# Re-laying fills, weight splits and high-half copies in a two-layer attention kernel

### What does this kernel compute?

```
# layer 0
x = xattn(LN1(x), LN1(x)) + x         # "self":  20 heads of 64, 256 keys
x = xattn(LN2(x), ctx) + x            # "cross": 20 heads of 64, ctx is 256 x 96
x = geglu(LN3(x)) + x                 # "ff": 160 -> 2*640 -> 160
# layer 1, 8 heads of 20, NCA = 4
hs     = mha(x Wq, enc Wk, enc Wv)    # "enc":  256 queries, 252 keys
ca_hs1 = mha(ca_q1, x, x)             # "ca":   96 distinct queries, 256 keys
ca_hs2 = mha(ca_hs1 Wq, ca Wk_ca, ca Wv_ca)   # "cq2, s2, p2T, c2T": 4 keys
out    = (hs + ca_hs2) Wout + b_out + x       # "c2w, final"
```

### Which lines change?

Six things, all of order:

- ScalarE, in every slot: the high-half copies of queries and keys (`QK_NAMES`) stand ahead of the early `pT` copies; other takes stay behind them.
- First two periods: the high split of the value weights goes from the end of slot 1 to the start of slot 2; the splits of the second layer-0 query weights (`wq20`, `wq21`) and of the feed-forward weights (`wf10`, `wf11`), and the load `lf1`, go to later slots; the query and key fills of batch 1 start one slot later.
- Third period, the slots of `ca` and `enc`: another order of fills, `s2` leaves them.
- Fourth period: steps of the small attention of the earlier batches take other slots.
- Last period: `cq1T` of batch 6 is filled in a slot of `enc`, not at the end of `cross`, and `v2_2` is filled one slot earlier.
- `final`: the product with `woutp` is issued ahead of the wait for `c2w`.

```diff
--- before.py
+++ after.py
@@ -60,14 +60,15 @@
     ("enc", -2, ["ctx+0 v2+1", "qk2+1 qk3+1 sum2-1 var2-1", "v3+1 v4+1 rows2-1 pt+0", "keyT-1 ln2T-1 res2-1"]),
 ]
 FIRST = [
-    ("self", 0, ["qk2+0 v0+0 wk1+0", "qk3+0 v1+0 res0+0 wk1r+0 wv1+0", "qk4+0 ctx+0 wv1r+0", "qk5+0 - wctx0+0 wv1m+0", "qk6+0 v2+0 stats0+1 wctx1+0",
-                 "qk7+0 v3+0 var0+1 lq2+0", "qk8+0 qk9+0 rows0+1", "v4+0 ln0T+1 res0+1 wq20+0", "qk0+1 v0+1", "qk1+1 v1+1 wq21+0"]),
+    ("self", 0, ["qk2+0 v0+0 wk1+0", "qk3+0 v1+0 res0+0 wk1r+0", "qk4+0 ctx+0 wv1+0 wv1r+0", "qk5+0 - wctx0+0 wv1m+0",
+                 "qk6+0 v2+0 stats0+1 wctx1+0", "qk7+0 v3+0 var0+1 lq2+0", "qk8+0 qk9+0 rows0+1", "v4+0 ln0T+1 res0+1",
+                 "- v0+1 low0+1", "qk0+1 v1+1"]),
 ]
 SECOND = [
-    ("self", 0, ["qk2+0 v2+0 lf1-1", "qk3+0 v3+0 sum1-1", "qk4+0 v4+0 var1-1", "qk5+0 - rows1-1 wf10-1", "qk6+0 ln1T-1 res1-1",
-                 "qk7+0 v2_0-1 low1-1 wf11-1", "qk8+0 qk9+0", "k2_0-1 v2_1-1 stats0+1 wsmall-1", "q2_0-1 v2_2-1 var0+1",
-                 "k2_1-1 v2_3-1 rows0+1"]),
-    ("cross", -1, ["q2_1-1 ln0T+1 res0+1", "q2_2-1 v2_4-1 low0+1 sum1+0", "k2_2-1 - var1+0", "q2_3-1 v0+1", "k2_3-1 -",
+    ("self", 0, ["qk1+0 v2+0 wq20-1", "qk2+0 v3+0 sum1-1", "qk3+0 v4+0 var1-1 wq21-1", "qk4+0 - rows1-1 lf1-1", "qk5+0 ln1T-1 res1-1",
+                 "qk6+0 v2_0-1 low1-1", "qk7+0 qk8+0 wf10-1", "qk9+0 k2_0-1 stats0+1 wsmall-1", "q2_0-1 v2_1-1 var0+1 wf11-1",
+                 "k2_1-1 v2_2-1 rows0+1"]),
+    ("cross", -1, ["q2_1-1 ln0T+1 res0+1", "q2_2-1 v2_3-1 low0+1 sum1+0", "k2_2-1 v2_4-1 var1+0", "q2_3-1 v0+1", "k2_3-1 -",
                    "q2_4-1 v1+1 rows1+0", "k2_4-1 cq1T-1 res1+0", "ln1T+0 v2+1", "qk0+1 ctx+0 low1+0", "qk1+1 v3+1"]),
 ]
 THIRD = [
@@ -76,14 +77,15 @@
     ("cross", -1, ["k2_1-1 q2_1-1", "q2_2-1 ff3-2 sum1+0", "k2_2-1 ff4-2 var1+0", "q2_3-1 v2_2-1", "k2_3-1 v2_3-1",
                    "q2_4-1 y2-2 rows1+0", "k2_4-1 v2_4-1 res1+0 stats0+1", "ln1T+0 x3T-2 var0+1 outres-2", "keyT-2 v2p-2 low1+0 rows0+1",
                    "q2T-2 ln0T+1 res0+1"]),
-    ("ca", -2, ["- blocks-2 low0+1", "qk0+1 v0+1 sum2-1", "qk1+1 v1+1 var2-1", "qk2+1 v2+1 rows2-1"]),
-    ("enc", -2, ["ctx+0 v3+1", "ln2T-1 cq1T-1 res2-1", "qk3+1 cq2-2 low2-1", "s2-2 keyT-1"]),
+    ("ca", -2, ["- blocks-2 low0+1", "qk0+1 - sum2-1", "qk1+1 v0+1 var2-1", "qk2+1 v1+1"]),
+    ("enc", -2, ["qk3+1 v2+1", "v3+1 cq1T-1 rows2-1", "ln2T-1 cq2-2 res2-1", "ctx+0 keyT-1 low2-1"]),
 ]
 FOURTH = [
-    ("self", 0, ["v4+0 qk4+0 s2exp-3 pt+0", "qk5+0 ff0-2 s2norm-3"] + STEADY[0][2][2:6]
-     + ["v2_0-1 p2T-3", "k2_0-1 c2T-3", "q2_0-1 y2-2", "c2w-3 x3T-2"]),
-    ("ca", -2, ["k2_1-1 v2_1-1", "q2_1-1 v2_2-1 sum1+0"] + STEADY[1][2][2:]),
-    ("cross", -1, STEADY[2][2][:2] + ["k2_2-1 blocks-2 low0+1"] + STEADY[2][2][3:]),
+    ("self", 0, ["v4+0 qk4+0 pt+0"] + STEADY[0][2][1:6]
+     + ["v2_0-1 s2-3 s2exp-3", "k2_0-1 v2_1-1 s2norm-3", "q2_0-1 y2-2", "p2T-3 x3T-2"]),
+    ("ca", -2, ["k2_1-1 c2T-3", "q2_1-1 c2w-3 sum1+0", "final-3 v2_2-1 var1+0 stats0+1 pt+0", STEADY[1][2][3]]),
+    ("cross", -1, ["q2T-2 v2_3-1 rows0+1 pt+0", STEADY[2][2][1], "k2_2-1 blocks-2 low0+1"] + STEADY[2][2][3:5]
+     + ["q2_4-1 v2_4-1 s2exp-2"] + STEADY[2][2][6:]),
     STEADY[3],
 ]
 
@@ -98,10 +100,10 @@
                    "k2_4-1 final-3", "qk0+0 keyT-2", "qk1+0 y2-2", "v0+0 x3T-2"]),
     ("self", 0, ["qk2+0 v2p-2", "qk3+0 v1+0 outres-2 sum2-1 var2-1", "qk4+0 blocks-2 rows2-1", "qk5+0 ln2T-1 res2-1", "qk6+0 v2+0 low2-1",
                  "qk7+0 v3+0", "qk8+0 ff0-1", "qk9+0 ff1-1", "v4+0 ff2-1", "ctx+0 ff3-1"]),
-    ("ca", -2, ["q2T-2 ff4-1", "k2_0+0 v2_0+0 sum1+0 var1+0", "k2_1+0 v2_1+0 rows1+0 pt+0", "ln1T+0 - res1+0 pt+0"]),
-    ("enc", -2, ["v2_2+0 v2_3+0 low1+0", "q2_0+0 y2-1", "x3T-1 cq2-2", "q2_1+0 s2-2"]),
+    ("ca", -2, ["q2T-2 ff4-1", "k2_0+0 v2_0+0 sum1+0 var1+0", "k2_1+0 v2_1+0 rows1+0 pt+0", "ln1T+0 v2_2+0 res1+0 pt+0"]),
+    ("enc", -2, ["v2_3+0 cq1T-1 low1+0", "q2_0+0 y2-1", "x3T-1 cq2-2", "q2_1+0 s2-2"]),
     ("cross", 0, ["v2_4+0 keyT-1 s2exp-2", "q2_2+0 v2p-1 s2norm-2", "k2_2+0 p2T-2", "q2_3+0 c2T-2", "k2_3+0 c2w-2", "q2_4+0 q2T-1",
-                  "k2_4+0 final-2", "blocks-1 cq1T-1", "- - outres-1", "- -"]),
+                  "k2_4+0 final-2", "blocks-1 -", "- - outres-1", "- -"]),
     ("ca", -1, ["- -", "- - sum2+0 var2+0", "- - rows2+0 pt+0", "ln2T+0 cq1T+0 res2+0"]),
     ("enc", -1, ["ff0+0 ff1+0", "ff2+0 cq2-1", "ff3+0 ff4+0", "s2-1 keyT+0 s2exp-1"]),
     ("none", 0, ["- - s2norm-1", "p2T-1 y2+0", "c2T-1 x3T+0"]),
@@ -162,6 +164,7 @@
     if size == 2 and slot.pair == 0:
         Y_ORDER.append((slot.kind, slot.batch))
 
+QK_NAMES = [f"{kind}{c}" for kind in ("qk", "q2_", "k2_") for c in range(10)]
 
 FILLS = {"pa": [("qk0", 0)], "pb": [("ln0T", 0), ("qk1", 0)]}
 HIGHS = [("qk0", 0), ("qk1", 0)]
@@ -637,6 +640,8 @@
                     for u in SLOTS[i - 2].units:
                         take_pT(u)
 
+                if slot.due("wv1") is not None:
+                    split_high(W_V1, 1)
                 for half in range(2):
                     if slot.due(f"wctx{half}") is not None:
                         split_high_ctx(half)
@@ -650,11 +655,15 @@
                     act.activation(wqca, wqca, ACT.Copy, scale=DH2 ** -0.5).then_inc(l1_scaled, 1)
                 for u in slot.units:
                     exps(u)
+                for bank_name, name, b in slot.fills:
+                    if name in QK_NAMES:
+                        take_fill(bank_name, name, b)
                 if slot.due("pt") is not None:
                     for u in SLOTS[i - 1].units:
                         take_pT(u)
                 for bank_name, name, b in slot.fills:
-                    take_fill(bank_name, name, b)
+                    if name not in QK_NAMES:
+                        take_fill(bank_name, name, b)
                 for n in ff_after(i, 1):
                     tanh(n)
                 for n in ff_after(i, 0):
@@ -663,8 +672,6 @@
                     b = slot.due("s2exp")
                     wait_taken(act, "s2", b)
                     act.activation(s2[:], s2[:], ACT.Exp).then_inc(sems["s2_exp"], 1)
-                if slot.due("wv1") is not None:
-                    split_high(W_V1, 1)
                 if slot.due("lq2") is not None:
                     act.wait_ge(w_lo_ready, DONE[W_CTX])
                     load_w(W_Q2)
@@ -1235,12 +1242,14 @@
                 elif name == "final":
                     g1 = next(n for n, (kind, of, _) in enumerate(GROUPS) if (kind, of) == ("enc", b)) + 1
                     pe.wait_ge(sems["o_ready"], g1 + 1)
+                    for t in range(TT):
+                        for g in range(QUADS):
+                            pe.matmul(bank_[:, t * DIM:(t + 1) * DIM], hsT[:, g, t * P:(t + 1) * P], woutp[:, g, :],
+                                      start=(t == 0 and g == 0), stop=False, skip_group_check=True)
                     wait_taken(pe, "c2w", b)
                     for t in range(TT):
-                        y = bank_[:, t * DIM:(t + 1) * DIM]
-                        for g in range(QUADS):
-                            pe.matmul(y, hsT[:, g, t * P:(t + 1) * P], woutp[:, g, :], start=(g == 0), stop=False)
-                        last = pe.matmul(y, ex[:, t * P:(t + 1) * P], c2w, start=False, stop=True)
+                        last = pe.matmul(bank_[:, t * DIM:(t + 1) * DIM], ex[:, t * P:(t + 1) * P], c2w, start=False, stop=True,
+                                         skip_group_check=True)
                 last.then_inc(sems[bank_name + "_ready"], 1)
 
             fill("pb", "ln0T", 0)
```

### What does the profiler show before the change?

The page is one execution under the profiler, slowest core; times in us unless marked ns, Lnnn a source line. Parts: engine busy times, 40 slices in busy tenths (PEclk is TensorE's granted clock), DMA queues, the critical chain, the costliest instruction groups (busy, mean ns, idle before and its releaser), DMA issues.

```text
span 1142.5 us, 26103 instructions
## 1 busy us (share of the span) xinstructions
PE 1094.7 (96%) x9264; PEld 888.3 (78%) x9264; DVE 717.9 (63%) x1870; ACT 813.3 (71%) x2593; POOL 509.2 (45%) x585
## 2 busy tenths in 40 slices
PE   5999999999999999999999999999999999999887
PEld 4877888887778878877778878887778887777665
DVE  6777666666665666656676566765666575554542
ACT  6768777776577777867777677777778667676644
POOL 2334544545443454534454444544445344444523
PEclk9999999999899999999999999999999999899687
DMA  9210000000000000000000000000000000000000
GB/s 256 83 41 2 1 6 1 1 2 7 5 1 7 8 1 5 1 7 7 2 5 1 13 1 5 1 2 13 1 5 2 7 1 1 1 1 8 2 6 7
DMA packets 13558, 15.15 MB, mean 13 GB/s; under 512 B 3252, under 2 KB 11192, under 8 KB 13432
## 3 DMA queue, kind: packets, MB, share of 16 engines
q1 hardware_dynamic: 12776, 11.19, 3.7%
q10 hardware_dynamic: 656, 2.31, 0.7%
HBM read 12.18 MB, written 1.31 MB: 12 GB/s over the span
## 4 chain that ended last, share of the span: by engine, by line
PE 77%; ACT 11%; DVE 6%; issue 5%; DMA 1%; SPq 0%; POOL 0%; ACTq 0%; DVEq 0%
PE o_bank L1091 14%; PE s_bank L1048 14%; PE t_bank L1063 13%; PE pa L1001 10%; PE y_bank L1109 7%; ACT prob L549 5%; PE pb L1001 5%; ACT pT L563 3%; PE pa L1009 3%; DVE nmax L724 2%; PE pb L1177 2%; PE pb L1009 2%; PE pa L1189 1%; ACT qk_hi L575 1%; DVE qk_lo L793 1%
## 5 line engine op out<-in xcount | busy, mean ns | idle before, releaser
L462 POOL TENSOR_TENSOR prob<-prob,rinv 128x512 f32<-128x512 f32 (+2 forms) x448 | 429.8, 980 | 597.2 <-DVE rinv L732 597.2
L549 ACT ACTIVATE prob<-s_bank,nmax 128x256 f32<-128x256 f32 (+2 forms) x832 | 382.5, 472 | 251.5 <-DVE nmax L724 220.9
L724 DVE TENSOR_REDUCE nmax<-s_bank 128x2 f32<-128x512 f32 (+1 forms) x384 | 246.6, 684 | 152.3 <-PE s_bank L1048 151.3
L563 ACT ACTIVATE pT<-t_bank 128x512 f32<-128x512 f32 (+1 forms) x448 | 228.1, 571 | 31.6 <-PE t_bank L1063 30.9
L1063 PE MATMUL t_bank<-ident,prob 128*128 128x128 f32 (+2 forms) x1664 | 223.8, 277 | 0.6 <-ACT pT L563 0.6
L1063 PEld LDWEIGHTS t_bank<-ident,prob 128*128 128x128 f32 (+2 forms) x1664 | 192.1, 145 | 10.1 <-issue 6.8
L1091 PE MATMUL o_bank<-pT,val_buf 128*64 128x256 f32 x1280 | 174.3, 393 | 13.3 <-ACT pT L563 13.2
L549 ACT ACTIVATION_READ_ACCUMULATOR prob<-s_bank,nmax 128x1 f32 (+1 forms) x832 | 168.7, 203 | 0.0
L793 DVE TENSOR_TENSOR qk_lo<-pa,qk_hi 128x512 fp32r<-128x512 f32 x145 | 100.1, 691 | 55.8 <-ACT qk_hi L575 55.6
L732 DVE RECIPROCAL rinv<-rsum 128x2 f32<-128x2 f32 (+1 forms) x448 | 69.7, 161 | 102.9 <-ACT prob L549 100.0
L1091 PEld LDWEIGHTS o_bank<-pT,val_buf 128*64 128x64 f32 x1280 | 77.8, 136 | 65.1 <-ACT pT L563 25.2
(11 more groups left out here) (229 smaller groups left out, 1905.8 us busy)
## 6 DMA issues: line engine op xcount, KB each, us to landing
wo<-in_w_o SPq DMA_DIRECT2D x2, 800.0 KB, 14.3
xs<-in_x SPq DMA_DIRECT2D x8, 160.0 KB, 2.4
second_buf<-in_w_main ACTq DMA_DIRECT2D x2, 640.0 KB, 4.2
out<-o_sb SPq DMA_DIRECT2D x8, 160.0 KB, 1.9
second_buf<-in_w_ctx SPq DMA_DIRECT2D x1, 960.0 KB, 12.5
second_buf<-in_w_rem ACTq DMA_DIRECT2D x2, 480.0 KB, 5.5
ctx_in<-in_ctx SPq DMA_DIRECT2D x8, 96.0 KB, 2.1
wf<-in_w_f SPq DMA_DIRECT2D x1, 400.0 KB
```

The costliest lines, as they stand in the source:

```text
L462: pool.tensor_tensor(p, p, r, ALU.mult).then_inc(sems["norm_ready"], 1)
L549: last = act.activation(prob[0:min(q, P), i % RING, t * k:t * k + k], s_bank[i % 2][0:min(q, P), t * TOK:t * TOK + k], ACT.Exp, bias=nmax[ ...
L563: act.activation(pT[:, i % RINGT, :, 0:q], src, ACT.Copy).then_inc(sems["pT_ready"], 1)
L724: dve.tensor_reduce(nmax[:, i % RINGT, :], s_bank[i % 2][:, :].rearrange("p (t k) -> p t k", t=2)[:, :, 0:k], AX.X, ALU.max, negate=True). ...
```

### What were the times without the change?

| | before |
|---|---|
| time, median of three runs | 1141.9 us (1135.22 to 1142.85) |
| profiled execution, its own time | 1144.41 us |
| its span | 1142.5 us |
| mean granted clock of TensorE | 0.972 |
| TensorE (PE) busy | 1094.7 us, 96% |
| ScalarE (ACT) busy | 813.3 us, 71% |
| VectorE (DVE) busy | 717.9 us, 63% |
| GpSimd (POOL) busy | 509.2 us, 45% |

### What was predicted before the run?

TensorE, busy for 96% of the span, was taken to bound the kernel, leaving only idle time and slow clock. The terms 1.5 + 1 + 1.7 + 0.5 = 4.7 us off 1141.9 us gave 1137 us, range 1127 to 1146 us.

### Faster or slower?

The edit saved 1.2% of the run time.

The changed kernel takes 1127.32 us (median of four runs, 1125.35 to 1129.39), the kernel before 1141.86 us in the same session: a ratio of 0.9881 with a 95% interval of 0.9844 to 0.9918, 14.5 us less. The forecast was 1137 us.

The account below looks back on a forecast made before the run.

Parts of the forecast that it names:

- faster by over 1%: Whole kernel: chance 0.15; would need the clock's dips to go in the middle and at the tail as well.
- What bounds the kernel: Whole kernel: TensorE is busy for 96% of the span, so only its idle time and slow clock can be won back.
- High halves ahead of the early probability copies: Some nine early-copy slots: fill bank free about 1.1 us earlier, probability copies 0.6 us later; counted zero, -3 to +5 us.
- Early weight splits and shifted fills: Between 30 and 90 us, where TensorE is idle for 2.9 us: 1.5 us taken back.
- Third period, 1 us of idle time and half of a 3.5 us dip of the clock: From 260 to 310 us: 1 us of 1.7 us idle and half of 3.5 us for a 0.93 clock won back.
- The dips would have to go in the middle of the kernel and at the tail as well: Middle and tail: condition for faster by over 1%, for which the rows were said to give no ground; chance 0.15.
- The output projection, 0.5 us: At the kernel's end: the projection no longer waits behind the last small copy, so its 0.5 us wait is covered.
- The way to the slower side: Nine attention outputs get probability copies 0.6 us later (5.4 us), one more clock dip costs 3.5 us: 1151 us.

### Why was the prediction right about the direction and too small?

The main cause of the measured outcome is TensorE's clock: the kernel went from 1141.9 to 1127.3 us, and the time lost at half clock (span times one minus the mean granted clock) from 28.4 to 18.0 us in the mean. In 44 runs of the kernel before each us of that loss goes with 0.79 us of span, so the 10.4 us are worth some 8.2 of the 13.7 us between the mean spans (1139.2 and 1125.5 us). The other 5.5 us came at equal loss, and 4.0 of them with one part alone, the copies of the high halves put first. The forecast was 1137 us, 4.7 us less, in a range of 1127 to 1146 us; the time lies 0.3 us inside the range's end, and faster by over 1% had been given a chance of 0.15 only. The direction was forecast; that the time still fell into the range is luck, as two of the three largest gains had been priced at zero or left out.

Where the kernel before lost most to the clock (window, its length, busy us of PE, PEld, DVE, ACT and POOL, granted clock, DMA share, GB/s):

```profile
960.00:1020.00 60.00, 56.08 (x449) 44.50 (x448) 32.83 (x98) 42.28 (x139) 25.62 (x31) 0.91 0.01 1
...
1050.00:1080.00 30.00, 27.69 (x176) 20.60 (x175) 15.64 (x49) 17.47 (x60) 14.71 (x20) 0.72 0.00 1
1080.00:1110.00 30.00, 26.39 (x189) 19.48 (x188) 13.93 (x48) 16.84 (x56) 9.51 (x14) 0.89 0.01 1
1110.00:1143.00 33.00, 24.81 (x157) 18.03 (x155) 9.15 (x26) 14.17 (x49) 9.59 (x12) 0.74 0.04 11
```

- **What bounds the kernel.** TensorE busy for 96% of the span, so only idle time and slow clock can be won: this held. Busy time fell by 13.4 us with the same matmuls, idle time by 2.9 us.
- **High halves ahead of the early probability copies, counted as zero.** This step failed. With this part alone the kernel took 1137.5 us in the median of ten, and 4.0 us less at equal loss. The forecast weighed a fill bank that comes free earlier against probability copies that come 0.6 us later. It overlooked what else waits for the high half: VectorE's low half, and behind it, in VectorE's order, the maxima of the next slot. VectorE's wait there fell from 1.88 to 0.32 us, and two slots of a cross attention went from 11.2 to 10.1 us, in each of three periods; two slots of a self attention gained 0.3 us in each of four.
- **Early weight splits and shifted fills, 1.5 us of idle time.** Failed. Between 30 and 90 us TensorE's idle time went from 2.9 to 3.5 us, and with this part alone the kernel is only 0.1 us shorter at equal loss. The part's gain, if any, is in the clock: 3.0 us less lost in the mean, its ratio to the kernel before 0.9979 with an interval that holds 1.
- **Third period, 1 us of idle time and half of a 3.5 us dip of the clock.** The idle time went the other way, 1.7 to 2.3 us between 260 and 310 us, so that term failed. The dip was the right thing to look at and was sized from 50 us of a stretch that went on behind it: at half clock for some 10 us, 5.1 us lost. With the third and fourth period's tables alone the loss fell from 28.4 to 22.7 us (ratio 0.9941, 0.9908 to 0.9974); with them put back it was 22.6 us against 18.0 us, in the same direction and not clear in seven runs.
- **"The dips would have to go in the middle of the kernel and at the tail as well; the rows give no ground for that."** They did shrink in part, and this is the larger miss. Time at half clock fell from 10.2 to 3.4 us near 980 us and from 41.0 to 31.0 us behind 1035 us, between the two profiled executions. With the last period's two moved fills and the new order of the output projection alone, the loss fell by 5.6 us (ratio 0.9953, 0.9916 to 0.9991); with them put back in the changed kernel it rose by 3.8 us to 21.8 us (1131.3 us). Not all of the 5.6 us need be this part's own: in its one profile 6.8 us of the 11.8 us less lost lie in the first 310 us, where its work is that of the kernel before. The windows above had shown 0.91 near 980 us and 0.72 to 0.89 behind 1050 us, some 26 us lost in all (60 x 0.09 + 30 x 0.28 + 30 x 0.11 + 33 x 0.26), seven times the dip that was priced.
- **The output projection, 0.5 us.** Its listed wait of 0.5 us is gone from the profile. It was run only with the last period's table, and both together make the kernel 0.9 us shorter at equal loss; no number is its own.
- **The way to the slower side**, nine outputs delayed by 0.6 us each and one more dip, 1151 us: TensorE's wait for probability copies came more often (34 times, not 29) but was shorter at its longest (1.2, not 1.9 us) and fell in sum from 17.1 to 14.4 us (with the new order of copies alone 36 times, 1.9 us at the longest, 15.9 us in sum). A new dip near 843 us did come, 20 us at 0.91, that is 1.8 us.

That the order of the work sets the odds of a fall of the clock, and not whether it falls, is shown only in part: five profiled executions had the old order in the third period, and the clock fell in four, once not, behind the same 1.2 us of idle time; three had the new order, with 0.5 us of idle time there in the full change, and it fell in none. That the shorter idle stretch is the reason was not tried by itself: the new order also puts other matmuls into these slots. The high-half order alone, which left the mean loss where it was, had its stretch near 980 us shortened like the full change (3.4 us), so the gain at that place can't be given to the last period's table alone. How the last 5 us of the loss divide between the last period's own slots and chance in the tail stays open: the parts alone sum to 14.1 us less lost (5.7 + 3.0 + 5.6 - 0.2), the whole change to 10.4 us.

The Trainium skill, page "TensorE: Matmul & The Clock Gate", section "What's actually happening", says that the gate follows how busy the engine has been, by a clock of its own that a kernel's start doesn't reset, and that the same kernel therefore has another number of slow matmuls at its start from run to run. The runs here vary likewise in the whole of their loss, 17.0 to 36.7 us in 31 runs of the kernel before, and not at the start alone: near 303 us the same order fell in one execution and not in another. The same section advises to take the ramp at the start, in a model, as under 1% of a typical span; all half clock of a run together, most of it in the middle and the tail, took 1.5 to 3.2% here, so here the measurement decides.

### What carries over to other kernels?

- Where TensorE is busy for 96% of the span, price the row of the granted clock along with the waits, over the whole span: 28 us were lost there, while of 48 us of idle time the whole change took 2.9 us in its profile.
- Ask of a reordered copy what stands behind its consumer in that engine's queue. A copy of 0.6 us that came 1.5 us earlier moved the next slot's whole softmax chain.
- Compare kernels by several runs with the clock of each, and split the time into the part lost to the clock and the rest: the rest had a spread of 0.4 to 1.6 us and showed 4 us plainly, while the totals had a spread of up to 4.6 us. Then fit how the span goes with the loss over many runs of one kernel (here 0.79), before a small change of the rest is read as the work of an edit.

### What did the runs show of the hardware?

- One kernel, one core, 31 runs: 1132.16 to 1147.46 us, and nearly all of it goes with the clock: about a straight line of span against loss they scatter by 0.7 us. The ten slowest runs had mean clocks of 0.968 to 0.972, the four fastest 0.982 to 0.985.
- In the third period the clock fell from 2.4 to 1.2 GHz in four profiled executions of five in which TensorE had just idled for 1.2 us (0.2 and 1.0 us) in matmuls that were otherwise back to back; it stayed at 1.2 GHz for 10 us in three of them and for 17 us in the fourth.
- Half clock costs less than half of its time where other engines were late anyway: in the four `enc` slots of the third period the same instructions took 21.0 us with 10.2 us at half clock and 17.3 us without, 3.7 us and not 5.1 us, as TensorE had no idle time while it ran slowly (10.00 busy of 10.00 us, against 9.12 us). This is also why a part that lowers the loss by 5.6 us raises the rest a little: over 44 runs of the kernel before, a us lost costs 0.79 us.
